# A merged attention pipeline: the projection ahead of the second scores, the embedding tables loaded first, and one product in another PSUM bank

### What is the reference?

```python
h = word_emb[x] + pos_emb + type_emb[mask]; h = layernorm(h) * gamma + beta
# first attention (a): per sequence, one head of width 256
xn = layernorm(h); attn = softmax(scale * (xn @ wq) @ (xn @ wk).T, axis=1) - eye
h = h + attn @ (xn @ (softmax(wv, axis=0) / 256).T)
# block (b, c): attention over the 16 heads of one token, then a soft mixture
xn = layernorm(h); g = rmsnorm(xn, gamma1)
q = g @ Wq + bq; k, v = split((g @ Wdown + bdown) @ Wup + bup)   # 16 heads of 16
x = xn + (softmax(einsum('bthd,btgd->bthg', q, k) / 4) applied to v) @ Wo + bo
h2 = rmsnorm(x, gamma2); gate = softmax(h2 @ Wg + bg)
h = h + x + einsum('btd,edf,bte->btf', h2, We, gate)
# then the causal attention (d, h) and the top-1 mixture (f)
```

### What does the change do?

Six things are changed together. TensorE's projection of tile t (products into banks 4 and 5) moves ahead of the second scores of tile t-1. The first expert product, `experts(0)`, moves ahead of the first attention's scores and transposes. The output product of the first attention goes into bank 4 in place of bank 1, after the head attention's output has been read from there; the first scores no longer wait for `a_done`, and the projection does. Three small products of the set-up use banks 5, 6 and 1 in place of 4, 6 and 5. The loads of the embedding tables are issued ahead of the first attention's weights, and the routing constants `cst` with the later weights. VectorE's softmax of the value weights moves behind the first step of the pipeline.

```diff
         load(ids[:], dr["idsT"], "ids_in")
-        load(wqT, rows(dr["L0_attn_wqT"], KD), "w0_in")
-        load(wkT, rows(dr["L0_attn_wkT"], KD), "w0_in")
-        load(w_vs, rows(dr["L0_attn_wvT"], KD), "w0_in")
         load(typ_i[:], dr["typesT"], "small_in")
...
         load(ident[:], dr["ident"], "small_in")
-        load(cst[:], dr["cst"], "small_in")
+        load(wqT, rows(dr["L0_attn_wqT"], KD), "w0_in")
+        load(wkT, rows(dr["L0_attn_wkT"], KD), "w0_in")
+        load(w_vs, rows(dr["L0_attn_wvT"], KD), "w0_in")
...
         load(w_router[:], rows(dr["routerT"], KD), "w1_in")
+        load(cst[:], dr["cst"], "w1_in")
...
                 transpose(b7[:, D:2 * D], x3[w % 2], KD, "c_T")
+            if t is not None:
+                if t == 0:
+                    pe.wait_ge(s["wf_s"], 4)
+                    pe.wait_ge(s["kv_dn"], 2)
+                pe.wait_ge(s["b_xT"], t + 1)
+                pe.wait_ge(s["a_done"], min(t + 3, B))
+                if due(t - 1):
+                    pe.wait_ge(s["b_OT"], t - 1)
+                    pe.wait_ge(s["b_x3"], t - 1)
+                product(b4, kt(xT[t % 2]), kt(w_qkv, 0, 2 * D), None)
+                product(b5[:, 0:D], kt(xT[t % 2]), kt(w_qkv, 2 * D, 3 * D), "b_qkv")
             if u is not None:
                 pe.wait_ge(s["b_aug"], 64 * (u + 1))
...
                 ins.then_inc(s["b_S2"], 1)
-            if t is not None:
-                if t == 0:
-                    pe.wait_ge(s["wf_s"], 4)
-                    pe.wait_ge(s["kv_dn"], 2)
-                pe.wait_ge(s["b_xT"], t + 1)
-                if due(t - 1):
-                    pe.wait_ge(s["b_OT"], t - 1)
-                    pe.wait_ge(s["b_x3"], t - 1)
-                product(b4, kt(xT[t % 2]), kt(w_qkv, 0, 2 * D), None)
-                product(b5[:, 0:D], kt(xT[t % 2]), kt(w_qkv, 2 * D, 3 * D), "b_qkv")
...
                 product(b7[:, D:D + E], kt(eT[w % 2]), kt(w_g), "c_lg")
+            if w is not None:
+                experts(0)
             if (q is not None or z is not None) and due(2 * i):
                 pe.wait_ge(s["b_exp"], 2 * i)
...
                 transpose(b2, xn[z % 2], KD, "a_T")
-            if w is not None:
-                experts(0)
...
-                pe.matmul(b1[:, 0:D], ET[q % 2], vn, start=True, stop=True).then_inc(s["a_O"], 1)
+                if u is not None:
+                    pe.wait_ge(s["b_OT"], u + 1)
+                pe.matmul(b4[:, 0:D], ET[q % 2], vn, start=True, stop=True).then_inc(s["a_O"], 1)
...
                     pe.wait_ge(s["a_E"], q + 1)
-                    pe.wait_ge(s["a_done"], q + 1)
...
-                    pe.matmul(PS[:, 4 + 2 * c, :], w_dT[:, c * P:(c + 1) * P], w_up, start=True, stop=True
+                    pe.matmul(PS[:, 5 + c, :], w_dT[:, c * P:(c + 1) * P], w_up, start=True, stop=True
...
-                pe.matmul(b5, dn_b, w_up, start=True, stop=True).then_inc(s["kv_ps"], 1)
+                pe.matmul(b1, dn_b, w_up, start=True, stop=True).then_inc(s["kv_ps"], 1)
...
-        dve.wait_ge(s["w0_in"], 48)
-        for k in range(KD):
-            dve.tensor_reduce(wv_small[:, k:k + 1], w_vs[:, k, :], AX.X, ALU.max, negate=True).then_inc(s["wv_mx"], 1)
...
-                dve.tensor_tensor(h[:, q, :], b1[:, 0:D], h[:, q, :], ALU.add).then_inc(s["a_done"], 1)
+                dve.tensor_tensor(h[:, q, :], b4[:, 0:D], h[:, q, :], ALU.add).then_inc(s["a_done"], 1)
...
-        for i in range(-6, B):
+        step_ab(-6)
+        dve.wait_ge(s["w0_in"], 48)
+        for k in range(KD):
+            dve.tensor_reduce(wv_small[:, k:k + 1], w_vs[:, k, :], AX.X, ALU.max, negate=True).then_inc(s["wv_mx"], 1)
...
+        dve.tensor_copy(ident_b[:], ident[:]).then_inc(s["ident_b"], 1)
+        for i in range(-5, B):
             step_ab(i)
```

More of the change, by code:

```diff
@@ L748, in step_ab @@
                 for c in range(KD):
-                    pe.matmul(PS[:, 4 + 2 * c, :], w_dT[:, c * P:(c + 1) * P], w_up, start=True, stop=True
+                    pe.matmul(PS[:, 5 + c, :], w_dT[:, c * P:(c + 1) * P], w_up, start=True, stop=True
                               ).then_inc(s["kv_ps"], 1)
-                pe.matmul(b5, dn_b, w_up, start=True, stop=True).then_inc(s["kv_ps"], 1)
-        pe.wait_ge(s["small_in"], 16 * 8)
+                pe.matmul(b1, dn_b, w_up, start=True, stop=True).then_inc(s["kv_ps"], 1)
+        pe.wait_ge(s["small_in"], 16 * 7)
         pe.wait_ge(s["wa"], 2)
@@ L864, in _ @@
         pe.wait_ge(s["ident_b"], 1)
-        pe.wait_ge(s["w1_in"], 16 * 7)
+        pe.wait_ge(s["w1_in"], 16 * 8)
         xn_T(0)
@@ L1058, in step_ab @@
                     act.wait_ge(s["kv_ps"], k + 1)
-                    copy(w_qkv[:, k, D:3 * D], PS[:, 4 + 2 * k, :], "wf_s", scale=col[:, k:k + 1])
+                    copy(w_qkv[:, k, D:3 * D], PS[:, 5 + k, :], "wf_s", scale=col[:, k:k + 1])
             if i == 0:
@@ L1164, in stats @@
             count = ready(dve, NORMS[x][1] + t + 1)
-            dve.wait_ge(s["small_in"], 16 * 8)
+            dve.wait_ge(s["small_in"], 16 * 7)
             dve.wait_ge(s[f"n{n}_st"], count)
@@ L1308, in step_ab @@
                 dve.wait_ge(s["kv_ps"], 3)
-                dve.tensor_tensor(b_qkv[:, D:3 * D], b5, b_up, ALU.add).then_inc(s["kv_dn"], 1)
+                dve.tensor_tensor(b_qkv[:, D:3 * D], b1, b_up, ALU.add).then_inc(s["kv_dn"], 1)
             if t is not None:
@@ L1407, in step_d @@
                 dve.tensor_copy(kT[q % 2][:].rearrange("p g t -> p (g t)"), b7).then_inc(s["h_kTs"], 1)
-        for i in range(-6, B):
+        step_ab(-6)
+        dve.wait_ge(s["w0_in"], 48)
+        for k in range(KD):
+            dve.tensor_reduce(wv_small[:, k:k + 1], w_vs[:, k, :], AX.X, ALU.max, negate=True).then_inc(s["wv_mx"], 1)
+        for k in range(KD):
+            dve.wait_ge(s["wv_ex"], k + 1)
+            dve.reciprocal(wv_small[:, 4 + k:5 + k], wv_small[:, 2 + k:3 + k]).then_inc(s["wv_ri"], 1)
+            dve.wait_ge(s["wv_ri"], k + 1)
+            dve.tensor_scalar(w_vs[:, k, :], w_vs[:, k, :], wv_small[:, 4 + k:5 + k], 1.0 / D, ALU.mult, ALU.mult
+                              ).then_inc(s["wv_s"], 1)
+        dve.tensor_copy(ident_b[:], ident[:]).then_inc(s["ident_b"], 1)
+        for i in range(-5, B):
             step_ab(i)
@@ L1437, in _ @@
         dve.wait_ge(s["e_lgs"], B)
+        dve.wait_ge(s["w1_in"], 16 * 8)
         chain(dve.tensor_reduce(r_max, LG[:], AX.X, ALU.max))
```

### Where does the old version spend its time?

How to read it: one execution, slowest core, us unless ns; L and a number is a source line. 1 busy time by engine, 2 the same in 40 slices (tenths; PEclk the granted TensorE clock), 3 DMA queues, 4 the chain that set the end, 5 groups by cost and what they waited for, 6 DMA issues and landing times.

```text
span 822.2 us, 16243 instructions
## 1 busy us (share of the span) xinstructions
PE 699.2 (85%) x5790; PEld 479.1 (58%) x5791; DVE 419.5 (51%) x910; ACT 268.3 (33%) x557; POOL 349.3 (42%) x593
## 2 busy tenths in 40 slices
PE   1766899999999999997789999988419999999993
PEld 1544556555665655553467777767306777777772
DVE  3755577777776566553567777663331222222221
ACT  1223444444433333342155565554101111111110
POOL 4873355555554443323444444442012444444441
PEclk9987799999999999999999999995559999999997
DMA  7400000000000000000592000000380111111110
GB/s 206 149 14 8 8 8 8 9 2 2 2 2 2 2 1 3 2 2 0 186 298 86 28 27 28 27 28 14 116 239 26 47 41 50 37 51 46 41 36 11
DMA packets 27508, 38.86 MB, mean 47 GB/s; under 512 B 5102, under 2 KB 20655, under 8 KB 27441
## 3 DMA queue, kind: packets, MB, share of 16 engines
q1 hardware_dynamic: 23360, 27.73, 11.2%
q0 software_dynamic: 4080, 10.23, 4.4%
HBM read 31.52 MB, written 7.21 MB: 47 GB/s over the span
## 4 chain that ended last, share of the span: by engine, by line
PE 66%; DVE 7%; POOL 6%; DMA 6%; ACT 5%; SPq 5%; issue 4%; DVEq 0%; POOLq 0%; ACTq 0%
PE PS L603 25%; PE PS L898 14%; PE PS L913 7%; PE PS L774 5%; POOL W L526 4%; DMA W<-W 3%; PE PS L597 3%; SPq L372 3%; PE PS L642 3%; PE PS L722 2%; PE PS L795 2%; ACT W L1087 2%; SPq L324 2%; PE PS L929 2%; ACT W L950 2%
## 5 line engine op out<-in xcount | busy, mean ns | idle before, releaser
L603 PE MATMUL PS<-W 128*128 128x256 f32 (+3 forms) x968 | 307.0, 459 | 19.7 <-ACT W L950 7.5
L603 PEld LDWEIGHTS PS<-W 128*128 128x128 f32 x968 | 162.4, 198 | 104.9 <-issue 70.7
L950 ACT ACTIVATE W<-PS 128x256 f32<-128x256 f32 (+2 forms) x210 | 81.1, 408 | 207.4 <-PE PS L597 95.0
L898 PE MATMUL PS<-W,late 128*128 x368 | 118.2, 465 | 1.8 <-DVE late L1517 1.8
L898 PEld LDWEIGHTS PS<-W,late 128*128 128x128 f32 x368 | 68.9, 193 | 33.8 <-issue 3.8
L597 PE MATMUL PS<-ident,W 128*128 128x128 f32 x288 | 50.8, 292 | 20.7 <-DVE W L1175 18.0
L433 POOL TENSOR_TENSOR rs<-rs,neghalf 128x1 f32<-128x1 f32 x96 | 57.0, 594 | 8.0
L597 PEld LDWEIGHTS PS<-ident,W 128*128 128x128 f32 x288 | 35.1, 147 | 41.2 <-issue 25.7
L556 POOL DMA_INDIRECT out<-v_all,si x23 | 23.2, 1008 | 81.5 <-DVE v_all L1494 81.5
L520 POOL TENSOR_TENSOR pad<-W 128x256 f32<-128x256 f32 x32 | 22.7, 730 | 68.3 <-DVE W L1392 68.3
L1205 DVE SCALAR_TENSOR_TENSOR W<-PS,W 128x256 f32<-128x256 f32 x64 | 30.8, 482 | 39.4 <-PE PS L603 38.2
(11 more groups left out here) (164 smaller groups left out, 1069.2 us busy)
## 6 DMA issues: line engine op xcount, KB each, us to landing
W<-in_gateT SPq DMA_DIRECT2D x8, 704.0 KB, 12.1
W<-in_upT SPq DMA_DIRECT2D x8, 704.0 KB, 11.3
W<-in_downT SPq DMA_DIRECT2D x8, 448.0 KB, 13.2
W<-in_L_ffn_We SPq DMA_DIRECT2D x8, 256.0 KB
W<-in_downT SPq DMA_DIRECT2D x8, 256.0 KB, 11.7
xn_rows<-W SPq DMA_DIRECT2D x16, 128.0 KB, 1.7
h_rows<-h SPq DMA_DIRECT2D x16, 128.0 KB, 1.8
W<-W SPq DMA_DIRECT2D x64, 2.0 KB
```

Source lines behind the costliest of these rows:

```text
L603: ins = pe.matmul(dst, a, b, start=n == 0, stop=n == len(lhsT) - 1)
L898: ins = pe.matmul(PS[:, 1 + 2 * half + n, 0:IH], xsT[u][:, k, :], w, start=k == 0, stop=k == KD - 1)
L950: act.activation(dst, src, ACT.Copy, **k).then_inc(s[sem], 1)
```

### How fast was the old version?

| what | before |
|---|---|
| time, median of 3 runs (lowest to highest) | 824.03 us (821.83 to 825.77) |
| the profiled execution's own time, its span | 823.94 us, 822.2 us |
| TensorE busy in the span | 699.2 us (85%) |
| VectorE, ScalarE, GpSimd busy | 419.5, 268.3, 349.3 us |
| DMA | 38.86 MB, mean 47 GB/s |

### Did it help?

Change in run time: -3.7%.

The changed kernel takes 794.97 us (median of four runs, 793.78 to 796.01), against 824.9 us for the kernel before in the same comparison. The ratio is 0.9631, with a 95% interval of 0.959 to 0.9672: 30 us less, where 20 were forecast. The time lies just under the lower end of the range. Where runs of a kernel fall into fast and slow ones, as they did in one experiment only, the ratio is of the fast ones alone and the median of all.

The account below looks back on a forecast made before the run. TensorE was taken to pace the kernel: 24.7 us of waits removed, less new waits, net 15 to 21 us, plus 2 to 3 us in the prologue. Expected: 824 less 20, 804 us, range 795 to 815.

Parts of the forecast that it names:

- TensorE paces the stage: From 75 to 385 us TensorE is busy 280.9 of 310 us at clock 0.98, so about 29 us are gaps.
- the DMA wait is filled: Second scores (L642): the projection, estimated at 2.8 us, moved ahead of them fills nearly all of the 18.7 us wait.
- the 1.39 us that the prediction read: Second scores in the step shown: TensorE's wait for the DMA of the maxima, less than the projection's estimated 2.8 us.
- 3 to 10 us taken off for new waits: Pipeline steps: 3 to 5 us of new wait for the exponentials, and 0 to 5 us for the gate chain.
- The other 0 to 5 us: Gate chain ahead of the next experts product: it gets less cover, which may cost 0 to 5 us.
- 6.0 us for the bank: First scores (L722): their 6.0 us wait for VectorE to empty bank 1 goes with the output product in bank 4.
- 2 to 3 us for the prologue: Prologue: fewer loads ahead start the first addition 3 to 5 us earlier; after the softmax's share, 2 to 3 us net.
- 24.7 for the two waits: Second and first scores: TensorE's waits of 18.7 and 6.0 us removed, together 24.7 us.

### Why the prediction fell short

**The main cause.** The time fell because TensorE, which paces the pipeline, lost nearly all its waits in every step, the one for the DMA of the maxima above all, under which the projection now runs (18.7 us of wait before, 0.9 after): a steady step went from 20.31 to 18.89 us, with idle time of 1.34 and 0.07 us. With TensorE's old order alone put back the kernel took 813.4 us, 18.5 more than the changed one; with bank 1 put back alone 807.5 us, 12.5 more; with the old prologue alone 798.3 us, 3.3 more.

**TensorE paces the stage, and the DMA wait is filled: right, and of the size forecast.** The list of waits put 18.7 us on the second scores; they fell to 0.9 us, and undoing the order cost 18.5 us. The projection measures 2.75 us where 2.8 was estimated. In a steady step of the kernel before the two waits were these; the 1.39 us that the prediction read were those of an unusual step:

```profile
192.82 1.17 PE L642 MATMUL PS<-W 25*128 25x128 f32 x32 [0.90 <-DMA W<-W]
...
205.53 1.17 PE L722 MATMUL PS<-W 24*128 24x128 f32 x32 [0.38 <-DVE h L1302]
```

The Trainium skill, Perfetto Trace Analysis, section Optimization Strategy, says that the same gap repeated on the engine that should be saturated can mean that there is not enough SBUF or PSUM for the next tile. This trace agrees for the first scores, whose 0.38 us in each steady step went with another bank; the 0.90 us ahead of the second scores went with the order alone.

**3 to 10 us taken off for new waits: this step failed.** The prediction took off 3 to 5 us because only one expert product (1.88 us) would stand between the second scores and what overwrites their banks, while the exponentials need 1.94 us. It left out the gates' logits, which stand there too and take 0.61 us. Both together keep TensorE from the first attention's scores for 2.27 us (235.03 to 237.30 us in the changed kernel, as products overlap a little). With the first expert product alone put back behind the first attention's scores and transposes, TensorE stood waiting for the exponentials and could go on 2.13 us after the logits began (205.03 to 207.16 us). So the cover suffices, by 0.14 us, and TensorE waited for the exponentials in one step only, the first, which has no expert product yet: 2.1 us. The other 0 to 5 us, for the gates ahead of the next expert product, did not show either: that product's wait would be time lost in the steady step, and there are only 0.07 us of it. Over the whole pipeline two other waits of TensorE grew, the products' for ScalarE's copies from 5.1 to 6.6 us and the maxima's transpose for VectorE from 3.1 to 5.2 us, none of it in the steady steps. The margin was the right thing to look at all the same: without the expert product in that place the kernel took 823.3 us in the median of ten runs, hardly less than before, and 811.9 us in the shortest, still 17 us over the changed kernel.

**6.0 us for the bank: mis-sized.** Two things were missed. One is in the first step, where the first scores waited 2.6 us more. The list of waits put it down to "issue" and not to VectorE, but the first scores started at 59.61 us, right after the addition that frees bank 1 had ended at 59.40. It went with bank 4, and with bank 1 put back alone it was there again, 2.6 us. From the timeline of the kernel before:

```profile
58.98 0.42 DVE L1302 TENSOR_TENSOR h<-PS,h 128x256 f32<-128x256 f32 x1
...
59.61 2.09 PE L722 MATMUL PS<-W 24*128 24x128 f32 x32 [2.61 <-issue]
```

The other is that the waits are not independent. With the new prologue in all four kernels the times are 820.6 us (old order, old bank), 813.4 (new bank alone), 807.5 (new order alone) and 795.0 (both): 7.2 and 13.2 us singly, 25.7 together. With the new order and bank 1, the wait for VectorE's addition grew from 6.0 to 9.4 us, because VectorE works through other tiles' statistics ahead of it (in one steady step the product was done at 193.5 us and the addition began at 194.36); bank 4 takes that back.

**2 to 3 us for the prologue: right in mechanism, and in size within the noise.** The first addition starts 4.05 us earlier, within the 3 to 5 forecast, and the softmax of the value weights, waiting until 13.31 us for its weights, takes part of it back. What stays is 3.3 us by undoing it and 4.3 us by doing it alone (824.9 less 820.6, with an interval of 1.6 to 5.9). In the traces the first second scores came 3.55 us earlier with the new prologue alone, but with the old one put back only 1.55 us later; where the rest of those 3.3 us went is not shown.

**The sum.** Made one after another, the prologue gave 4.3, the bank 7.2 and the order 18.5 us; as steps from one kernel to the next they must add up to the 29.9 measured, and the share of bank and order depends on which comes first. The forecast had 24.7 for the two waits, which gave 25.7, less 3 to 10, and 2 to 3 for the prologue. Without the subtraction that did not come it would have been about 797 us.

### What carries over to other kernels?

When work moves ahead of a wait, list what it covered where it stood: here the projection had hidden the exponentials, and its move paid 18.5 us only because another product took that place. When an engine has several short waits in one step, do not value them one by one: closing one lets the engine reach the next sooner, and that wait grows (6.0 to 9.4 us here), so the parts are worth less singly than together. In a list of waits, look also at rows put down to "issue", and compare their ends with the instruction that the program waits for.

### What did the hardware show beyond that?

The half-clock stretches of TensorE at the start follow its waits. In the kernel before it was busy for 3.09 of the 6 us from 56 us and for 0.95 of the next 6, which were granted 0.78 and 0.50; the 6 us from 68 us, in which it was busy for 5.78, still got 0.58. After gaps in the 6 us from 80 us (busy for 3.47) those from 86 us were granted 0.50, that is 1.2 GHz, and from 98 us on it was 1.00, that is 2.4 GHz. By stretch, kernel before:

```profile
56.00:62.00 6.00, 3.09 (x38) 2.46 (x36) 2.69 (x8) 0.90 (x3) 4.71 (x8) 0.78 0.09 23
62.00:68.00 6.00, 0.95 (x17) 0.59 (x17) 4.07 (x7) 3.13 (x5) 1.07 (x2) 0.50 0.01 1
68.00:74.00 6.00, 5.78 (x39) 3.72 (x40) 0.00 (x0) 1.94 (x2) 0.00 (x0) 0.58 0.00 0
...
80.00:86.00 6.00, 3.47 (x49) 2.32 (x53) 4.27 (x8) 0.47 (x2) 1.92 (x5) 0.77 0.08 22
86.00:92.00 6.00, 3.65 (x47) 2.77 (x44) 1.66 (x5) 3.77 (x7) 1.66 (x4) 0.50 0.02 4
```

In the changed kernel the first two steps, from one start of the second scores to the next, were granted 0.90 and 1.00 in place of 0.74 and 0.90, and with the old order alone put back 0.75 and 0.92. That is part of why these two steps gained 7.05 us together, where two steady ones gain 2.84. The steady steps, whose gaps were 0.38 and 0.90 us, were at 1.00 before and after.

The Trainium skill, TensorE: Matmul & The Clock Gate, section HAM oscillation — how this bites in real kernels, describes a kernel whose waits for DMA leave TensorE idle between tiles, so that each tile starts at the half clock. The first steps here agree, with 0.74 granted across 21.06 us that held 5.6 us of gaps.
